# Expert biases as one full-height high-low product, and the router's tanh taken from the two best logits

## What was changed

The weights `wt` are laid three times into the columns of a 128 x 128 tile `w3` (high, high, low) and transposed at full height. The biases stand in three bands of rows of `eb2` (high, low, high), both as fp32r, so that one product over 128 rows gives high x high + high x low + low x high. Router weights and router biases are halved once in the set-up, and tanh of the two best logits' difference is taken by ScalarE from `top`, one tile at a time. The one-hot table compares with the integer numbers. `gap` and `topf` go. The parts of the diff that are left out are the new semaphores and the counts of the set-up's waits.

```diff
@@ -94,7 +94,9 @@
         bu_half = sb("bu_half", [P, BLK])
         bo_rows = sb("bo_rows", [P, D])
         rb_rows = sb("rb_rows", [P, E])
-        eb2 = sb("eb2", [T * E, T * D])
+        BAND = 32
+        eb_f = sb("eb_f", [P, T * D])
+        eb2 = sb("eb2", [P, T * D], F32R)
         neg_half = sb("neg_half", [P, TILES])
         WB_COLS = 32
         wb = sb("wb", [P, WB_COLS])
...
@@ -154,14 +156,13 @@
         lg = sb("lg", [P, T, E])
         top = sb("top", [P, T, 8])
         topi = sb("topi", [P, T, 8], U32)
-        topf = sb("topf", [P, T, 2])
-        gap = sb("gap", [P, T])
         th_g = sb("th_g", [P, T])
         w12 = sb("w12", [P, T, 2])
         oh = sb("oh", [P, T, 2, E])
         ohw = sb("ohw", [P, T, 2, E])
         wt = sb("wt", [P, T, E])
-        wT = sb("wT", [T * E, P])
+        w3 = sb("w3", [P, P])
+        wT = sb("wT", [P, P], F32R)
         Y = sb("Y", [P, 2, T, E * D])
         x1w = sb("x1w", [P, T, D])
         outb = sb("outb", [P, 2, T, D])
...
@@ -355,8 +359,8 @@
                 for dst, src in ((iota[:], iota8),
                                  (bo_rows[:], bo.partition_broadcast(P)),
                                  (rb_rows[:], router_b.partition_broadcast(P)),
-                                 (eb2[0:E, 0:D], expert_b),
-                                 (eb2[E:2 * E, D:2 * D], expert_b)):
+                                 *((eb_f[b * BAND + t * E:b * BAND + (t + 1) * E, t * D:(t + 1) * D], expert_b)
+                                   for b in range(3) for t in range(T))):
                     sp.dma_start(dst, src).then_inc(rest_in, 16)
                 for r in range(4):
                     sp.dma_start(xin[:, r], x_row[r]).then_inc(x_in[r], 16)
...
@@ -528,6 +532,7 @@
 
                 if i == FIRST_EXPERTS:
                     pe.wait_ge(lo_made, 5)
+                    pe.wait_ge(eb_lo, 1)
                 if on[1]:
 
                     project_rows(K_BANK, wk, range(1, 2), k_ready[1], n[1])
...
@@ -541,8 +546,9 @@
 
                     turn(1, (gated_s, n[2] - 1), (ttlo_s, n[3] - 1), (pT_s[0], n[2] - 1), (thu_s, n[1] - 1),
                             (wT_s, n[4] - 1))
-                    till(pe, wt_s, n[4])
-                    transpose(WT_BANK[0:T * E, 0:P], wt[:].rearrange("p t e -> p (t e)")).then_inc(wT_ready, 1)
+                    till(pe, w3hi_s, n[4])
+                    till(pe, w3lo_s, n[4])
+                    transpose(WT_BANK[:, 0:P], w3[:]).then_inc(wT_ready, 1)
                 if on[3]:
 
                     turn(1, (v_s_s, n[1] - 1), (xtf_s, n[0] - 1), (x1_s, n[3] - 1))
...
@@ -698,7 +704,7 @@
                 if on[4]:
                     till(act, wT_ready, n[4])
                     till(act, wb_ready, n[4] - 1)
-                    nc.scalar.copy(wT[:], WT_BANK[0:T * E, 0:P]).then_inc(wT_s, 1)
+                    nc.scalar.copy(wT[:], WT_BANK[:, 0:P]).then_inc(wT_s, 1)
                 if on[2]:
                     exps(1, 1, n[2])
                     norm_probs(0, n[2])
...
@@ -742,9 +748,12 @@
                     exps(2, 1, n[1])
                 if on[3]:
 
-                    till(act, gap_s, n[3])
+                    till(act, top_s, n[3])
                     till(act, w12_s, n[3] - 1)
-                    nc.scalar.activation(th_g[:], gap[:], ACT.Tanh, scale=0.5).then_inc(thg_s, 1)
+                    for t in range(T):
+                        last = nc.scalar.activation(th_g[:, t:t + 1], top[:, t, 1:2], ACT.Tanh,
+                                                    bias=top[:, t, 0:1], scale=-1.0)
+                    last.then_inc(thg_s, 1)
                 if on[1]:
                     exps(3, 0, n[1])
                     till(act, v_ready, n[1])
...
@@ -778,6 +788,13 @@
                 dve.wait_ge(hi_made, total)
                 for w, full in parts:
                     V.tensor_tensor(w[1][:], full, w[0][:].bitcast(F32), ALU.subtract).then_inc(lo_made, 1)
+
+            def split_biases():
+
+                V.tensor_copy(eb2[:], eb_f[:]).then_inc(eb_hi, 1)
+                dve.wait_ge(eb_hi, 1)
+                low = slice(BAND, 2 * BAND)
+                V.tensor_tensor(eb2[low], eb_f[low], eb2[low].bitcast(F32), ALU.subtract).then_inc(eb_lo, 1)
 
             def mask_logits():
 
...
@@ -846,7 +863,9 @@
                     mask_columns()
             drive1(dve, step1)
 
-            dve.wait_ge(rest_in, 16 * 5)
+            dve.wait_ge(rest_in, 16 * 9)
+            V.tensor_scalar(rb_rows[:], rb_rows[:], 0.5, None, ALU.mult).then_inc(halved, 1)
+            V.tensor_scalar(stage_e[:, E * D:EW], stage_e[:, E * D:EW], 0.5, None, ALU.mult).then_inc(halved, 1)
 
 
             mask_rows = maskT[:].rearrange("p s a t -> p (s a) t")
...
@@ -887,9 +906,22 @@
                 if i == 1:
                     bias_table()
                 if i == FIRST_EXPERTS - 1:
+                    dve.wait_ge(halved, 2)
                     split([(we, stage_e[:])], 5)
+                    split_biases()
+                if on[4]:
+
+                    till(dve, wt_s, n[4])
+                    till(dve, wT_ready, n[4] - 1)
+                    V.tensor_copy(w3[:].rearrange("p (b c) -> p b c", c=BAND)[:, 0:2, 0:T * E].bitcast(F32R),
+                                  wt[:].rearrange("p t e -> p (t e)").unsqueeze(1).to_broadcast([P, 2, T * E]))\
+                        .then_inc(w3hi_s, 1)
                 if on[2]:
                     norm_probs(2, n[2])
+                if on[4]:
+                    till(dve, w3hi_s, n[4])
+                    V.tensor_tensor(w3[:, 2 * BAND:2 * BAND + T * E], wt[:].rearrange("p t e -> p (t e)"),
+                                    w3[:, 0:T * E], ALU.subtract).then_inc(w3lo_s, 1)
                 if on[1]:
                     till(dve, khi_s, n[1])
                     V.tensor_tensor(k2[1][:], K_BANK[:], k2[0][:].bitcast(F32), ALU.subtract).then_inc(klo_s, 1)
...
@@ -972,6 +1004,7 @@
                     norm_sums(0, n[1])
                 if on[3]:
 
+                    till(dve, thg_s, n[3] - 1)
                     till_alone(dve, lg_s, n[3])
                     for t in range(T):
                         last = V.max(top[:, t], lg[:, t])
...
@@ -983,22 +1016,17 @@
                     for t in range(T):
                         last = V.max_index(topi[:, t], top[:, t], lg[:, t])
                     last.then_inc(topi_s, 1)
-                    till(dve, top_s, n[3])
-                    till(dve, thg_s, n[3] - 1)
-                    V.tensor_tensor(gap[:], top[:, :, 0], top[:, :, 1], ALU.subtract).then_inc(gap_s, 1)
                 if on[1]:
                     logits(3, 1, n[1])
                 if on[3]:
-                    till(dve, topi_s, n[3])
-                    V.tensor_copy(topf[:], topi[:, :, 0:2]).then_inc(topf_s, 1)
-
                     till(dve, thg_s, n[3])
                     V.tensor_scalar(w12[:, :, 0], th_g[:], 0.5, 0.5, ALU.mult, ALU.add)
                     V.tensor_scalar(w12[:, :, 1], th_g[:], -0.5, 0.5, ALU.mult, ALU.add).then_inc(w12_s, 1)
 
-                    till(dve, topf_s, n[3])
+                    till(dve, topi_s, n[3])
                     V.tensor_tensor(oh[:], iota[:].unsqueeze(1).unsqueeze(1).to_broadcast([P, T, 2, E]),
-                                    topf[:].unsqueeze(3).to_broadcast([P, T, 2, E]), ALU.is_equal).then_inc(oh_s, 1)
+                                    topi[:, :, 0:2].unsqueeze(3).to_broadcast([P, T, 2, E]),
+                                    ALU.is_equal).then_inc(oh_s, 1)
                 if on[2]:
 
                     for pair in range(BLK):
...
@@ -1017,7 +1045,6 @@
                     norm_sums(2, n[1])
                 if on[3]:
                     till(dve, ohw_s, n[3])
-                    till(dve, wT_ready, n[3] - 1)
                     V.tensor_tensor(wt[:], ohw[:, :, 0], ohw[:, :, 1], ALU.add).then_inc(wt_s, 1)
             drive2(dve, step2)
 
```

More of the change, by code:

```diff
@@ L245, in metaformer_kernel @@
         topi_s = sem("topi_s")
-        topf_s = sem("topf_s")
-        gap_s = sem("gap_s")
+        halved = sem("halved")
         w12_s = sem("w12_s")
@@ L251, in metaformer_kernel @@
         wt_s = sem("wt_s")
+        w3hi_s = sem("w3hi_s")
+        w3lo_s = sem("w3lo_s")
+        eb_hi = sem("eb_hi")
+        eb_lo = sem("eb_lo")
         prob_s = sems("prob_s", H)
@@ L338, in _ @@
             sp.dma_start(xg[:, 0], x_group[0]).then_inc(group_in[0], 16)
-            sp.wait_ge(consts, 3)
+            sp.wait_ge(consts, 4)
             for dst, src in ((ident[:], eye), (wb[:, 0:H], Wb),
@@ L449, in _ @@
             pe.wait_ge(lo_made, 4)
-            pe.wait_ge(rest_in, 16 * 5)
+            pe.wait_ge(rest_in, 16 * 9)
             def split_product(dst, left, right):
@@ L762, in _ @@
             V.memset(wb[:], 0.0).then_inc(consts, 1)
-            V.memset(eb2[:], 0.0).then_inc(consts, 1)
+            V.memset(eb_f[:], 0.0).then_inc(consts, 1)
+            V.memset(w3[:], 0.0).then_inc(consts, 1)
```

(4 more changed lines are left out.)

## The computation

```python
def _L0_ffn_ref(x, router_w, router_b, expert_w, expert_b):
    router_probs = softmax(x @ router_w + router_b)          # 8 experts
    top_p, top_i = top_k(router_probs, 2)
    top_p = top_p / sum(top_p)
    expert_out = einsum('bnd,edc->bnec', x, expert_w) + expert_b
    gathered = take_along_axis(expert_out, top_i[..., None], axis=2)
    return einsum('bnk,bnkc->bnc', top_p, gathered)

t = t + _L0_ffn_ref(_ln_t(t), ...)
```

## The kernel as it stood

| what | value |
|---|---|
| time, median of 3 runs | 3876.93 us (3876.79 to 3877.45) |
| the profiled execution's own time | 3875.02 us |
| its span | 3873.2 us |
| TensorE matmul (PE) busy | 3760.9 us, 97% |
| VectorE (DVE) busy | 3497.5 us, 90% |
| ScalarE (ACT) busy | 3306.3 us, 85% |
| GpSimd (POOL) busy | 2829.3 us, 73% |
| chain that ended last | PE 89%, ACT 6%, issue 3%, DVE 1% |
| granted clock of TensorE | 0.996 |

### Its profile

The page is one execution under the profiler, slowest core; times in us unless marked ns, Lnnn a source line. Parts: engine busy times, 40 slices in busy tenths (PEclk is TensorE's granted clock), DMA queues, the critical chain, the costliest instruction groups (busy, mean ns, idle before and its releaser), DMA issues.

```text
span 3873.2 us, 121911 instructions
## 1 busy us (share of the span) xinstructions
PE 3760.9 (97%) x29700; PEld 3103.0 (80%) x29700; DVE 3497.5 (90%) x15831; ACT 3306.3 (85%) x9345; POOL 2829.3 (73%) x4324
## 2 busy tenths in 40 slices
PE   6889999999999999999999999999999999999997
PEld 3368888888888888888888888888888888888886
DVE  9969999999999999999999999999999999999997
ACT  7988888888888888888888888888888888888885
POOL 7957777777777777777777777777777777777775
PEclk9999999999999999999999999999999999999998
DMA  6510000000000000000000000000000000000000
GB/s 194 175 32 19 18 19 19 19 19 18 19 18 19 19 19 19 18 19 18 19 19 19 19 18 19 18 19 19 19 19 18 19 18 19 19 19 19 18 19 12
DMA packets 111719, 104.84 MB, mean 27 GB/s; under 512 B 10544, under 2 KB 110912, under 8 KB 111552
## 3 DMA queue, kind: packets, MB, share of 16 engines
q1 hardware_dynamic: 111680, 104.40, 8.6%
HBM read 69.75 MB, written 34.60 MB: 27 GB/s over the span
## 4 chain that ended last, share of the span: by engine, by line
PE 89%; ACT 6%; issue 3%; DVE 1%; POOL 0%; DMA 0%; ACTq 0%; SPq 0%; DVEq 0%; POOLq 0%
PE bank L456 41%; PE bank L415 17%; PE bank L507 12%; PE bank L552 6%; PE bank L483 6%; PE bank L560 4%; ACT pT L684 4%; PE bank L436 1%; ACT xg L651 1%; ACT xt L658 0%; DVE bn L811 0%; ACTq L275 0%; DMA xg<-in_x_dram 0%; ACT tt_hi L734 0%; POOL ln L1043 0%
## 5 line engine op out<-in xcount | busy, mean ns | idle before, releaser
L670 ACT ACTIVATE prob<-prob,neg_max 128x256 f32<-128x256 f32 x2048 | 1019.8, 503 | 4.7 <-DVE neg_max L861 4.7
L861 DVE CUSTOM_DVE_ANT_0 prob<-bank,neg_bias 128x256 f32<-128x256 f32 x2048 | 797.0, 417 | 49.2 <-issue 46.1
L882 DVE TENSOR_TENSOR Y<-bank,wt 128x384 f32<-128x384 f32 (+1 forms) x1536 | 751.4, 506 | 24.4 <-PE bank L456 2.1
L684 ACT COPY pT<-bank 128x512 f32<-128x512 f32 x1024 | 596.5, 583 | 122.6 <-PE bank L415 122.6
L1087 POOL TENSOR_TENSOR Y<-Y 128x512 f32<-128x512 f32 x512 | 665.1, 1299 | 7.2 <-DVE Y L882 7.2
L677 ACT ACTIVATE prob<-prob,rsum 128x256 f32<-128x256 f32 x1536 | 666.4, 501 | 0.6 <-DVE rsum L869 0.6
L1101 POOL TENSOR_TENSOR rstd<-ve,neg_half 128x2 f32<-128x2 f32 x256 | 182.4, 712 | 606.6 <-DVE ve L938 606.6
L456 PE MATMUL bank<-we_hi,tt_hi 128*128 128x384 f32 (+1 forms) x1536 | 535.6, 349 | 31.9 <-DVE tt_lo L960 3.2
L415 PE MATMUL bank<-ident,prob 128*128 128x128 f32 x4096 | 545.8, 276 | 3.3 <-DVE prob L874 1.3
L507 PE MATMUL bank<-pT,v_s 128*64 128x256 f32 x4096 | 499.8, 386 | 0.0
L456 PE MATMUL bank<-we_hi,tt_lo 128*128 128x384 f32 (+1 forms) x1536 | 494.1, 322 | 0.0
(11 more groups left out here) (120 smaller groups left out, 10734.3 us busy)
## 6 DMA issues: line engine op xcount, KB each, us to landing
xg<-in_x_dram SPq DMA_DIRECT2D x32, 1024.0 KB, 5.7
xin<-in_x_dram SPq DMA_DIRECT2D x256, 128.0 KB, 2.0
out_dram<-outb SPq DMA_DIRECT2D x256, 128.0 KB, 1.7
pair_bias<-pb SPq DMA_DIRECT2D x128, 8.0 KB
neg_bias<-pair_bias SPq DMA_DIRECT2D x1, 896.0 KB, 5.4
stage_e<-in_L_ffn_expert_w_dram SPq DMA_DIRECT2D x1, 512.0 KB, 6.6
mask_q<-in_L_conv_mask_dram SPq DMA_DIRECT2D x1, 256.0 KB, 3.3
stage_w<-in_L_conv_Wq_dram SPq DMA_DIRECT2D x1, 128.0 KB, 8.3
```

What stands on the lines that cost most here:

```text
L670: nc.scalar.activation(prob[:, h, a], prob[:, h, a], ACT.Exp, scale=-1.0, bias=neg_max[:, h, a:a + 1], accum_out=sums[:, h, a:a + 1])\
L684: nc.scalar.copy(pT[:, h], PT_BANK[h][:]).then_inc(pT_s[h], 1)
L861: V.tensor_tensor_reduce(prob[:, h, a], SC_BANK[h][:, a * L:(a + 1) * L], neg_bias[:, h, a], 1.0, 0.0, ALU.add, ALU.min, neg_max[:, h, a:a ...
L882: V.tensor_tensor(Y[:, buf, t, first * D:(first + num) * D].rearrange("p (e c) -> p e c", e=num), bank[:, 0:num * D].rearrange("p (e c) -> ...
```

## A guess before measuring

TensorE's queue and a loop through VectorE and TensorE bind almost together; the loop becomes 11.93 - 1.02 + 1.15 + 1.75 = 13.8 us, likeliest 13.85 us a step, 59 us less: 3818 us, between 3785 and 3885.

## On the chip

Change in run time: +0.91%.

The changed kernel took 3914.06 us in the median of four runs (3905.49 to 3917.32), the kernel before 3877.19 us: a ratio of 1.0091, 95% interval 1.0074 to 1.0109. It is slower by 37 us, 0.14 us in each of 256 steps.

What follows compares the result with a forecast made beforehand.

Steps and rivals of the forecast that it cites:

- One pass instead of float32: On TensorE, the bias product as one high-low pass instead of 0.63 us in f32: about 0.4 us saved each step.
- a loop through VectorE and TensorE: VectorE from x1w to wt 11.93 us, TensorE from wt back to x1w 2.15 us; forecast to become 13.8 us.
- TensorE's own queue: TensorE's instructions one after another, busy 97% of the span; said to bind at almost the same time as the loop.
- The transpose's input comes 1.15 us behind wt: On VectorE, two copies at about 0.18 us each, the second behind two normalisations of prob, 2 x 395 ns.
- wt comes earlier by the 1.02 us of gap and topf: On VectorE, removing gap (420 ns) and topf (600 ns) brings wt up to 1.0 us earlier.
- the worse case: On VectorE, the weights wait for ScalarE's tanh, behind five exponentials: the loop takes up to 14.0 us.
- Slower, if the integer comparison inherits the price of topf: On VectorE, reading integers costs topf's 600 ns: loop 14.2 us or more, about 3915 us; chance of slower overall 0.15.
- the first term: VectorE's way from x1w to wt without gap and topf: 11.93 - 1.02, given as 10.91 us.
- the other two: From wt to the transpose's complete input, 1.15 us, and from there over TensorE back to x1w, 1.75 us.

Runs made afterwards that it cites:

- the router part: The kernel before with only the halved router, tanh from the two best logits, integer comparison, and no gap and topf: 3856.38 us, ratio 0.9955.

## Looking back

### Why the prediction was wrong

The change was forecast to take 59 us off and put 37 us on. The main cause of the slowdown is the new input of the transpose: TensorE waits 0.65 us in each step for the 155 ns subtraction that makes the weights' low part, which stands on VectorE behind two normalisations of `prob`. With that subtraction left out the kernel took 3737 us instead of 3914 us; with it moved ahead of the normalisations, 3825 us. The forecast had this lateness in its sum. What it had wrong is the saving that was to pay for it: without `gap` and `topf` the weights `wt` were to come 1.02 us earlier in the step, and they came 0.33 us earlier.

Point by point:

- *One pass instead of float32 saves about 0.4 us of TensorE in each step.* Right: the product's time until the next one starts fell from 0.63 to 0.20 us. Without the low part, when TensorE waited only 0.06 us a step for its input, the kernel stood 136 us under the kernel before that ran beside it (3873 us), 0.53 us a step, with the router part's own small gain in it.
- *The end is set by a loop through VectorE and TensorE: x1w to wt, wt to the transpose's input, and on to the next x1w.* Right, and the step that the traces show is this loop: in one step of the changed kernel 11.75 us (1997.35, where x1w started in the step before, to 2009.10) + 0.86 us + 1.56 us = 14.17 us. TensorE's own queue no longer binds.
- *The transpose's input comes 1.15 us behind wt.* Nearly right, and on the safe side: 0.86 us in three steps of four, as the two normalisations took 0.66 us together and not 2 x 395 ns. In the fourth, VectorE stood idle 0.43 us between wt and its copy (15.0 us in 35 times over 140 steps). The kernel before had an idle time of 0.35 us there too, but its transpose needed only `wt`, which was already made; now the path leads through the copy, which costs about 0.1 us a step on the mean. The rows are unrolled by four, so this is probably where the loop goes round; no run isolated it.
- *wt comes earlier by the 1.02 us of gap and topf.* This is the step that failed. From x1w to wt the step shown took 12.02 us before (the forecast had 11.93 us, as it took off a mean step) and 11.75 us after; over sixteen steps of each kernel, from 2011 to 2240 us, it took 12.04 and 11.70 us on the mean: 0.33 us came of 1.02 us. The 420 and 600 ns were read as the price of two tiny instructions, but most of it was time in which VectorE stood behind a running GpSimd instruction. In the kernel before gap ran from 2006.60 to 2007.07, while GpSimd's addition ran from 2005.76 to 2007.05; topf ran from 2007.33 to 2007.89, and the next addition from 2007.13 to 2007.87. In all 18 steps between 2000 and 2250 us gap and topf end 0.01 to 0.03 us behind these two additions. In the changed kernel the first weight ran from 2007.30 to 2008.02 and the second addition from 2007.27 to 2008.00. In three of four steps the first weight is held so (0.62 to 0.72 us); in the fourth it slips through in 0.17 us and the second weight takes 0.72 us. The instruction that was removed handed its wait to the next one: the two weights together took 311 ns before and 832 ns after, 0.52 us more, and another 0.2 us went into their wait for the tanh. In the changed kernel with the second addition cut to a sixteenth, the two weights lost 0.49 us and the kernel 0.48 us a step. No run cut GpSimd's work in the kernel before, so for gap and topf themselves the common ends are the evidence.
- *Up to 0.2 us more if the weights wait for ScalarE's tanh.* Right: 0.2 us a step. It was counted as the worse case; it is the usual one.
- *Slower, if the integer comparison inherits the price of topf.* Wrong: the comparison took 179 ns with integers and 178 ns with floats. That its 3915 us lie beside the measured 3914 us is chance.

The rows of the kernel before, and then the start of the step of the changed kernel, on which the fourth point rests:

```profile
1997.09 0.43 DVE L902 TENSOR_TENSOR x1w<-bank,x 128x256 f32<-128x256 f32 x1 [0.49 <-PE bank L560]
...
2005.76 1.29 POOL L1121 TENSOR_TENSOR Y<-Y 128x512 f32<-128x512 f32 x1
...
2006.60 0.47 DVE L988 TENSOR_TENSOR gap<-top 128x2 f32<-128x2 f32 x1
...
2007.13 0.74 POOL L1127 TENSOR_TENSOR outb<-Y 128x256 f32<-128x256 f32 x1
...
2007.33 0.56 DVE L993 CAST topf<-topi 128x4 f32<-128x4 uint32 x1
...
2007.81 0.16 DVE L996 TENSOR_SCALAR w<-th_g 128x2 f32<-128x2 f32 x1
```
```profile
1997.35 0.42 DVE L934 TENSOR_TENSOR x1w<-bank,x 128x256 f32<-128x256 f32 x1 [0.63 <-PE bank L566]
```

The loop was forecast as 10.91 + 1.15 + 1.75 = 13.8 us. The same sixteen steps of the changed kernel measure 11.70 + 0.98 + 1.56 = 14.24 us: the first term is 0.79 us too small, and the other two, 0.17 and 0.19 us too large, hide nearly half of that.

The Trainium skill states the mechanism, in "SBUF — State Buffer", section "Who interferes with whom": VectorE and GpSimd share a pair of SBUF ports as an exclusive lock, whichever starts first holds it for its whole instruction, and the other one is blocked; copies, casts and tensor_scalar in a two-port mode take part, as does a tensor_tensor with two inputs in SBUF against a GpSimd instruction that reads SBUF. This case's traces agree, with the common ends above (2008.02 and 2008.00) and the fall from 534 to 188 ns. The lock itself is not in the trace; the runs show that the duration follows GpSimd's instruction.

### What to carry to other kernels

Before the duration of a small instruction is counted as a saving, look at what ran on GpSimd beside it: in this kernel instructions over 2 to 4 elements that took 0.4 to 0.6 us and ended with a GpSimd instruction were mostly waiting, and taking them out moved the wait to the next one. Where two engines hand a result round in every step, add up the whole loop and put each new instruction of the path ahead of the work that nobody waits for; here the place of a 155 ns subtraction was worth 89 us. A shorter product gained nothing here until its input came in time: with the product and its new input alone the kernel took 3968 us, with the low part left out 3737 us.

### What the hardware showed

- VectorE's wait for GpSimd is recorded as the instruction's own duration and not as idle time: the same tensor_scalar over 128x2, the first of the two weights, took on the mean 155 ns in the kernel before, 534 ns in the changed kernel, 676 ns without the low part and 188 ns with GpSimd's addition cut short.
- A product over 16 rows in float32, recorded as two instructions, kept TensorE for 0.63 us until the next product started; one over 128 rows of the same 256 columns in fp32r, recorded as one, for 0.20 us. The taller product was the cheaper one; no run changed the type alone.
- A comparison that reads the integer numbers in place of floats costs no more (179 and 178 ns), and two tanh instructions over 128x1, at 287 ns each on the mean, stand in for one over 128x2 at 203 ns.
